# Keys stage strip by strip, skip product in the ordering stage, and a reciprocal by rows with a spreading product

### Which function is being tuned?

```python
def _mst_bfs_np(fm):                       # per image: L = 3136 tokens on a 4-connected grid
    nrm = np.linalg.norm(f, axis=1) + 1e-08
    cos = (f[e_u] * f[e_v]).sum(1) / (nrm[e_u] * nrm[e_v])
    wgt = np.exp(1.0 - cos)                # minimum spanning tree over these keys, then BFS order and parents
    ...
def _ln(x, w, b):
    mu = jnp.mean(x, -1, keepdims=True)
    var = jnp.mean((x - mu) ** 2, -1, keepdims=True)
    return (x - mu) * jax.lax.rsqrt(var + EPS) * w + b
def _layer(x, p, tree):
    xn = _ln(x, p['norm1_w'], p['norm1_b'])
    xz = xn @ p['in_proj_w'].T
    xs, z = jnp.split(xz, 2, axis=-1)
    ...                                    # 3x3 depthwise convolution
    u = jax.nn.silu(xs).reshape(Bn, L, D_IN)
    x_dbl = u @ p['x_proj_w'].T
    dts = jax.nn.softplus(x_dbl[..., :R] @ p['dt_proj_w'].T + p['dt_proj_b'])
    Bs, Cs = (x_dbl[..., R:R + 1], x_dbl[..., R + 1:R + 2])
    w = jnp.exp(dts * A)
    feat = dts * Bs * u
    Hh = _tree_scan(feat, w, bfs_idx, bfs_par)
    y = (Cs * Hh + p['Ds'] * u).reshape(Bn, HH, WW, D_IN)
    y = _ln(y, p['out_norm_w'], p['out_norm_b']) * jax.nn.silu(z)
    x = x + y @ p['out_proj_w'].T
    h = _ln(x, p['norm2_w'], p['norm2_b'])
    h = jax.nn.gelu(h @ p['fc1_w'].T + p['fc1_b'], approximate=False)
    return x + h @ p['fc2_w'].T + p['fc2_b']
```

### Which lines change?

In the keys stage the squares for lengths and for variances are taken in one interleaved order, strip by strip; each strip's root and reciprocal follow within the next strip's work. GpSimd scales strips 0 to 2, VectorE strip 3, and each strip is stored when it is scaled. The weights are loaded by the sync engine's queue after the rows, where ScalarE's queue issued them ahead of its first square. `make_taps` moves into strip 2. In the ordering stage VectorE multiplies `nat` by `Ds` before it is stored, and the same product leaves the output stage. In the output stage the variance is formed with tokens on partitions (four products with one column each), the root and the reciprocal work on 128 x 4 values, VectorE spreads them over a scaled identity of 128 x 4 x 128, a product with ones replicates them onto 96 partitions in `ps_v`, and VectorE multiplies that with the centred, weighted values which ScalarE has copied from `ps_c` to `cT`. New semaphores are declared for these steps.

```diff
+SQUARES = [("length", 0), ("var", 0), ("length", 1), ("var", 1), ("length", 2), ("var", 2), ("length", 3), ("length", 4),
+           ("var", 3)]
 def keys_stage(nc, s, layer):
...
                 sp.dma_start(rows[STRIP][p0:p0 + k, :, :], x_rows[p0 + 1:p0 + 1 + k, 0]).then_inc(s.rows_in[STRIP], 16)
+            s.load_weights(sp, layer)
             for j in range(STRIP):
-                sp.wait_ge(s.xn_ready, STRIP * base + j + 1)
+                if j < STRIP - 1:
+                    sp.wait_ge(s.xn_scaled, (STRIP - 1) * base + j + 1)
+                else:
+                    sp.wait_ge(s.xn_ready, base + 1)
                 sp.dma_start(xn_rows[:, j], rows[j][:, :, :]).then_inc(s.keys_stored, 16)
...
         def _(act):
-            s.load_weights(act, layer)
-            for j in range(STRIP + 1):
-                act.wait_ge(s.rows_in[j], 16 * (base + 1) * (B if j == STRIP else 1))
-                if j >= 1 or layer >= 1:
-                    act.wait_ge(s.squares_used, (2 * STRIP + 1) * base + j)
-                act.activation(squares[:, :, :], rows[j][:, :, :], ACT.Square).then_inc(s.squares_ready, 1)
+            def square(which, j):
+                spot = SQUARES.index((which, j))
+                last = (which, j) == ("var", STRIP - 1)
+                if which == "length":
+                    act.wait_ge(s.rows_in[j], 16 * (base + 1) * (B if j == STRIP else 1))
+                else:
+                    act.wait_ge(s.centred, STRIP * base + j + 1)
+                if not last and spot + len(SQUARES) * base > 0:
+                    act.wait_ge(s.squares_used, len(SQUARES) * base + spot)
+                act.activation((prod if last else squares)[:, :, :], rows[j][:, :, :], ACT.Square).then_inc(s.squares_ready, 1)
+            def deviation(j):
+                act.wait_ge(s.var_ready, STRIP * base + j + 1)
+                act.activation(var[:, j, :], var[:, j, :], ACT.Sqrt).then_inc(s.std_ready, 1)
+            square("length", 0)
+            for j in range(1, STRIP):
+                square("var", j - 1)
+                square("length", j)
+                deviation(j - 1)
+            square("length", STRIP)
+            square("var", STRIP - 1)
             act.wait_ge(s.n2_ready, base + 1)
             act.activation(n2[:, :, :], n2[:, :, :], ACT.Sqrt).then_inc(s.lengths_ready, 1)
-            for j in range(STRIP):
-                act.wait_ge(s.centred, STRIP * base + j + 1)
-                act.wait_ge(s.squares_used, (2 * STRIP + 1) * base + STRIP + 1 + j)
-                act.activation(squares[:, :, :], rows[j][:, :, :], ACT.Square).then_inc(s.squares_ready, 1)
-            act.wait_ge(s.var_ready, base + 1)
-            act.activation(var[:, :, :], var[:, :, :], ACT.Sqrt).then_inc(s.std_ready, 1)
+            deviation(STRIP - 1)
             act.wait_ge(s.weights_in, 16 * s.weight_loads * (base + 1))
             act.activation(s.w["exp_A"][:, :], s.w["exp_A"][:, :], ACT.Exp)
+        @block.gpsimd
+        def _(pool):
+            for j in range(STRIP - 1):
+                pool.wait_ge(s.inverse_ready, STRIP * base + j + 1)
+                pool.tensor_tensor(rows[j][:, :, :], rows[j][:, :, :], var[:, j, :].unsqueeze(2).to_broadcast([STRIPS, HW, C]),
+                                   ALU.mult).then_inc(s.xn_scaled, 1)
         @block.vector
...
             link(dve.memset(norms[:, :, :, :], 1.0))
-            for j in range(STRIP + 1):
-                dve.wait_ge(s.squares_ready, (2 * STRIP + 1) * base + j + 1)
-                ins = dve.tensor_reduce(n2[:, j, :], squares[:, :, :], AX.X, ALU.add)
-                ins.then_inc(s.squares_used, 1)
-            dve.wait_ge(s.squares_used, (2 * STRIP + 1) * base + STRIP + 1)
-            dve.nop().then_inc(s.n2_ready, 1)
+            def summed(which, j):
+                spot = SQUARES.index((which, j))
+                dve.wait_ge(s.squares_ready, len(SQUARES) * base + spot + 1)
+                out, src = (n2, squares) if which == "length" else (var, prod if j == STRIP - 1 else squares)
+                dve.tensor_reduce(out[:, j, :], src[:, :, :], AX.X, ALU.add).then_inc(s.squares_used, 1)
+                dve.wait_ge(s.squares_used, len(SQUARES) * base + spot + 1)
+            def variance(j):
+                summed("var", j)
+                ts(var[:, j, :], var[:, j, :], 1.0 / C, EPS, ALU.mult, ALU.add).then_inc(s.var_ready, 1)
+            def inverse(j):
+                dve.wait_ge(s.std_ready, STRIP * base + j + 1)
+                dve.reciprocal(var[:, j, :], var[:, j, :]).then_inc(s.inverse_ready, 1)
+                if j == STRIP - 1:
+                    dve.wait_ge(s.inverse_ready, STRIP * (base + 1))
+            def scale(j):
+                tt(rows[j][:, :, :], rows[j][:, :, :], var[:, j, :].unsqueeze(2).to_broadcast([STRIPS, HW, C]),
+                   ALU.mult).then_inc(s.xn_ready, 1)
             for j in range(STRIP):
+                dve.wait_ge(s.rows_in[j], 16 * (base + 1))
                 link(tt(prod[:, 0:HW - 1, :], rows[j][:, 0:HW - 1, :], rows[j][:, 1:HW, :], ALU.mult))
                 link(dve.tensor_reduce(dots[:, 0, j, 0:HW - 1], prod[:, 0:HW - 1, :], AX.X, ALU.add))
+                if j >= 1:
+                    variance(j - 1)
+                dve.wait_ge(s.rows_in[j + 1], 16 * (base + 1) * (B if j + 1 == STRIP else 1))
                 link(tt(prod[:, :, :], rows[j][:, :, :], rows[j + 1][:, :, :], ALU.mult))
                 link(dve.tensor_reduce(dots[:, 1, j, :], prod[:, :, :], AX.X, ALU.add))
+                if j >= 1:
+                    inverse(j - 1)
+                summed("length", j)
+                if j == 2:
+                    s.make_taps(dve, layer, link)
                 link(dve.tensor_reduce(mean[:, j, :], rows[j][:, :, :], AX.X, ALU.add))
                 link(ts(mean[:, j, :], mean[:, j, :], 1.0 / C, None, ALU.mult))
-                ins = tt(rows[j][:, :, :], rows[j][:, :, :],
-                         mean[:, j, :].unsqueeze(2).to_broadcast([STRIPS, HW, C]), ALU.subtract)
-                ins.then_inc(s.centred, 1)
+                tt(rows[j][:, :, :], rows[j][:, :, :],
+                   mean[:, j, :].unsqueeze(2).to_broadcast([STRIPS, HW, C]), ALU.subtract).then_inc(s.centred, 1)
                 dve.wait_ge(s.centred, STRIP * base + j + 1)
-                dve.wait_ge(s.squares_ready, (2 * STRIP + 1) * base + STRIP + 1 + j + 1)
-                dve.tensor_reduce(var[:, j, :], squares[:, :, :], AX.X, ALU.add).then_inc(s.squares_used, 1)
-            dve.wait_ge(s.squares_used, (2 * STRIP + 1) * (base + 1))
-            ts(var[:, :, :], var[:, :, :], 1.0 / C, EPS, ALU.mult, ALU.add).then_inc(s.var_ready, 1)
+            summed("length", STRIP)
+            dve.nop().then_inc(s.n2_ready, 1)
+            variance(STRIP - 1)
             dve.wait_ge(s.lengths_ready, base + 1)
...
             link(tt(norms[:, 1, :, :], n2[:, 0:STRIP, :], n2[:, 1:STRIP + 1, :], ALU.mult))
+            inverse(STRIP - 1)
+            scale(STRIP - 1)
             link(dve.reciprocal(norms[:, :, :, :], norms[:, :, :, :]))
...
             ts(dots[:, :, :, :], dots[:, :, :, :], -1.0, 1.0, ALU.mult, ALU.add).then_inc(s.keys_ready, 1)
-            dve.wait_ge(s.std_ready, base + 1)
-            link(dve.reciprocal(var[:, :, :], var[:, :, :]))
-            for j in range(STRIP):
-                tt(rows[j][:, :, :], rows[j][:, :, :],
-                   var[:, j, :].unsqueeze(2).to_broadcast([STRIPS, HW, C]), ALU.mult).then_inc(s.xn_ready, 1)
-            s.make_taps(dve, layer, link)
             dve.sem_clear(s.keys_step)
...
                     load(t + 2)
-                sp.wait_ge(s.nat_ready, first + t + 1)
-                sp.dma_start(nat_t[t], v["nat"][t % 3][:, :, :]).then_inc(s.nat_stored[t % 3], 16)
                 sp.wait_ge(s.feat_ready, first + t + 1)
...
                 sp.dma_start(wf_t[t], v["wf"][t % 2][:, :, :]).then_inc(s.wf_stored[t % 2], 16)
+                sp.wait_ge(s.skip_ready, first + t + 1)
+                sp.dma_start(nat_t[t], v["nat"][t % 3][:, :, :]).then_inc(s.nat_stored[t % 3], 16)
             sp.wait_ge(s.weights_blank, 5 * (layer + 1))
...
                 ins.then_inc(s.feat_ready, 1)
+                dve.wait_ge(s.feat_ready, first + t + 1)
+                tt(n[:, :, :], n[:, :, :], w["Ds"][:, :].unsqueeze(1).to_broadcast([128, OSUB, D_IN]), ALU.mult).then_inc(s.skip_ready, 1)
             for t in range(MIDWAY):
...
         yT = sb("yT", [HALF, 2, OTILE], 2)
-        x2T, sqT, stdT, xnT = sb("x2T", [C, OTILE], 3), sb("sqT", [C, OTILE], 2), sb("stdT", [C, OTILE], 2), sb("xnT_o", [C, OTILE], 2)
+        x2T, sqT, cT, xnT = sb("x2T", [C, OTILE], 3), sb("sqT", [C, OTILE], 2), sb("cT", [C, OTILE], 2), sb("xnT_o", [C, OTILE], 2)
+        inverse, spread = sb("inverse", [128, OSUB], 2), sb("spread", [128, OSUB, 128], 2)
         hT, x3T = sb("hT", [128, HPARTS, OTILE], 2), sb("x3T", [C, OTILE], 2)
...
```

(38 more changed lines are left out.)

### What did one profiled run look like?

How to read it: one execution, slowest core, us unless ns; L and a number is a source line. 1 busy time by engine, 2 the same in 40 slices (tenths; PEclk the granted TensorE clock), 3 DMA queues, 4 the chain that set the end, 5 groups by cost and what they waited for, 6 DMA issues and landing times. The chain is left out here.

```text
span 10084.7 us, 94535 instructions
## 1 busy us (share of the span) xinstructions
PE 6243.1 (62%) x23268; PEld 3723.0 (37%) x23268; DVE 6405.4 (64%) x11785; ACT 3637.8 (36%) x6466; POOL 3302.6 (33%) x3279
## 2 busy tenths in 40 slices
PE   0299996424444556881299996424444556776999
PEld 0144444313333333330144444313333333335776
DVE  4788993425555667885888972425555667997333
ACT  1121225633333334662121225634343334555211
POOL 0000004667777772000000004667777771001000
PEclk9999996555555557995699996555555558997999
DMA  4111115657776554332111115757776553333552
GB/s 128 58 42 39 45 43 169 231 137 211 216 211 145 145 128 111 117 104 54 59 46 34 45 44 178 231 133 214 217 214 141 144 127 106 104 103 95 112 109 62
DMA packets 799043, 1223.22 MB, mean 121 GB/s; under 512 B 293892, under 2 KB 640237, under 8 KB 783569
## 3 DMA queue, kind: packets, MB, share of 16 engines
q1 hardware_dynamic: 601324, 813.07, 27.1%
q0 software_dynamic: 162240, 366.93, 15.2%
q10 hardware_dynamic: 35253, 40.60, 1.5%
HBM read 693.69 MB, written 584.29 MB: 127 GB/s over the span
## 5 line engine op out<-in xcount | busy, mean ns | idle before, releaser
L619 PE MATMUL ps_c<-padded,taps 96*96 96x392 f32 x4608 | 1585.0, 503 | 29.1 <-ACT gate L660 29.1
L619 PEld LDWEIGHTS ps_c<-padded,taps 96*96 96x96 f32 x4608 | 755.1, 166 | 858.9 <-issue 756.5
L854 POOL MEMSET padding<- 128x2304 int32 x2 | 4.0, 2023 | 2416.5 <-POOLq L708 2416.5
L1059 PE MATMUL ps_coef_up<-ident,coef_up 128*96 128x128 f32 x1152 | 313.1, 427 | 669.3 <-ACT coef_up L1229 613.7
L1161 POOL DMA_INDIRECT mid_wf<-rows_up,rec_up x576 | 583.4, 1013 | 318.2 <-DVE rows_up L1199 170.8
L669 ACT ACTIVATE uT<-ps_c,w_conv_b 96x392 f32<-96x392 f32 x256 | 135.5, 578 | 1520.5 <-PE ps_c L619 1520.5
L1153 POOL DMA_INDIRECT wf_up<-mid_wf,rec_up x576 | 599.1, 1040 | 231.6 <-issue 153.6
L1300 POOL DMA_INDIRECT parents_down<-mid_hidden,rec_down x576 | 609.0, 1057 | 180.1 <-issue 128.4
L1309 POOL DMA_INDIRECT mid_hidden<-rows_down,rec_down x576 | 599.6, 1041 | 194.4 <-issue 166.8
L1059 PE MATMUL ps_base_down<-ident,base_down 128*96 128x128 f32 x1152 | 313.6, 427 | 552.3 <-DVE base_down L1355 552.3
L1193 DVE TENSOR_TENSOR_SCAN scanT_up<-coefT_up,scanT_up,ps_base_up 96x256 f32<-96x256 f32 x576 | 397.7, 730 | 359.5 <-PE ps_base_up L1059 338.8
(11 more groups left out here) (509 smaller groups left out, 15502.5 us busy)
## 6 DMA issues: line engine op xcount, KB each, us to landing
mid_wf<-wf_w_w SPq DMA_DIRECT2D x98, 1536.0 KB, 6.1
mid_sorted<-sorted_up SPq DMA_DIRECT2D x288, 384.0 KB
sorted_down<-mid_sorted SPq DMA_DIRECT2D x288, 384.0 KB
bands_gp<-mid_band_rows SPq DMA_DIRECT2D x48, 840.0 KB, 6.8
mid_gate<-gate ACTq DMA_DIRECT2D x128, 294.0 KB, 2.6
mid_uT<-uT SPq DMA_DIRECT2D x128, 294.0 KB
uT_w_w<-mid_uT SPq DMA_DIRECT2D x98, 384.0 KB
mid_nat<-nat_w_w SPq DMA_DIRECT2D x98, 384.0 KB, 7.1
```

The lines of the kernel that those rows point to most:

```text
L619: last = pe.matmul(f["ps_c"][slot][0:HALF, h, 0:TILE], s.taps[:, h * TAPS + tap, :], f["padded"][:, h, m * TROWS + tap // 3:m * TROWS + ta ...
L1059: last = pe.transpose(bank[0:HALF, h, j * 128:(j + 1) * 128], src[:, j, h * HALF:(h + 1) * HALF], s.ident[:, :])
```

### How long did it take before?

| | us |
|---|---|
| median of 3 runs | 10107.71 (10085.02 to 10110.64) |
| the profiled execution | 10086.55, span 10084.7 |
| keys stage of layer 1: first load issued, first square, next stage's first VectorE work | 63.87, 124.10, 405.71 |
| keys stage of layer 2: the same | 4590.19, 4649.64, 4930.01 |
| one turn of the output stage, layer 1 and layer 2 | 13.65, 15.32 |
| busy: TensorE, VectorE, ScalarE, GpSimd | 6243.1, 6405.4, 3637.8, 3302.6 |

### What did the forecast say?

The prediction took VectorE, starting late, to set the keys stage's time, and expected output turns of about 13.85 us from TensorE's work and waits. Its sum was 10107.7 - 200 + 10 - 72 = about 9845 us, range 9785 to 9925.

### What happened to the run time?

The edit saved 2.6% of the run time.

The changed kernel takes 9837.64 us (median of 3, 9831.97 to 9841.51) against 10107.71 us: a ratio of 0.9739, 95% interval 0.9716 to 0.9762.

What follows compares the result with a forecast made beforehand.

Steps and rivals of the forecast that it cites:

- its three other terms: Keys stages 200 us less in all, output stage 10 us more in layer 1 and 72 us less in layer 2.
- The keys stage, forecast as 100 us a layer: Keys stage: VectorE starts near 78 us, stage ends near 298 us instead of 405.7; 100 us off each layer.
- The ordering stage, forecast as unchanged: Ordering stage: VectorE idles 4.83 us a tile, so the 0.96 us skip product hides there.
- The output stage of layer 2, forecast as 72 us less: Output stage, layer 2: turns of about 13.85 us in place of 15.32, 49 x 1.47 = 72 us less.
- The output stage of layer 1, forecast as 10 us more: Output stage, layer 1: turns of about 13.85 us in place of 13.65, 49 x 0.2 = 10 us more.
- where 0.6 was allowed: Output stage: ScalarE's new copy delays the GELU that the shared bank waits for by up to 0.6 us.
- The strongest way to end slower: Keys and output stages: GpSimd products hold VectorE some 23 us each, turns 15.5 and 15.9 us; about 10165 us; slower 0.02.

### Why the forecast of 9845 us came out close, and which step of it was wrong

The forecast was 9845 us and the kernel took 9837.64. That it came out so close is luck: the forecast put the ordering stages at no change and they lost 50.9 us, and its three other terms together came out 48.3 us better than forecast. The main cause of the gain was named rightly: the two keys stages, 341.7 to 230.4 us and 339.7 to 231.3 us, 219.7 us of the 248.9 us by which the span fell.

- **The keys stage, forecast as 100 us a layer.** Measured 111.3 and 108.4 us. The mechanism is as forecast: VectorE starts at 75 us and not at 129, a whole strip takes 46.8 us (47 forecast, though the terms named for it add up to 46.2) and the four together 189.8 us with the weight taps in the third, one scaling of 5.76 us takes the place of four in 22.76, and the stage's end, forecast at 298 us, came at 294.4. The term was worked out as 107 us and then taken as 100, if GpSimd's scaling did not hold VectorE up. It hardly did: GpSimd's 9.18 us products run for the most part beside reductions, which keep their 5.75 us, and cost VectorE 3.4 us a layer in the weight taps alone. With only the weight loads put back on ScalarE's queue the stages took 261.8 and 262.3 us, so that queue is worth 31 us a layer. The other 80 us are the strip order: before, VectorE and ScalarE took turns over one `squares` buffer, 4.8 us of wait for each of four lengths (19 us) and four variances (19 us), and VectorE scaled all strips (17 us more). VectorE's first products run ahead of the squares (23 us), and with three strips stored on the way the gap between VectorE's last work and the next stage fell from 12.7 to 6.4 us. These add up to 85 us, and to 81 less the 3.4 us of the weight taps, against 80 measured.
- **The ordering stage, forecast as unchanged: wrong.** The step said that VectorE idles 4.83 us a tile, so that a 0.96 us product hides. VectorE did hide it. The stages still grew from 598.9 to 624.2 us and from 598.6 to 624.2 us, 50.9 us together, because they are bound by GpSimd's scatter and the product held that up. A scatter issue that begins during the product takes 1.67 us in place of 0.97. With the same product reading `Ds` from PSUM, at the same place and length, the stages took 599.7 and 596.8 us and the kernel 9780.5 us. That settles it: the product's second input from SBUF did it, not its work, nor the stores that moved with it. The Trainium skill, page "SBUF — State Buffer", section "Who interferes with whom", has the rule: a VectorE instruction with two SBUF inputs contends with a GpSimd instruction that reads SBUF, and one with at most one such input, outside its two-port modes, does not. The traces agree, 1.670 against 0.966 us, for an issue that takes its offsets from the SBUF tile `spot_int`.
- **The output stage of layer 2, forecast as 72 us less.** Measured 79.6 us, 73.6 of them in the first 43 turns, which went from 15.32 to 13.61 us in the mean (13.85 forecast). The cause was right: VectorE was the limit of a 15.32 us turn, and both the skip product (39.7 us, by a run with only the new reciprocal undone, 749.5 us) and the reciprocal (39.9 us) came off it. With both gone TensorE's order and ScalarE set the turn, so the parts don't add up for whoever does only one: with the new reciprocal in and the skip product back in this stage it took 712.9 us, 3.3 us more than now. So the new reciprocal without the moved product has 76.3 of the 79.6 us.
- **The output stage of layer 1, forecast as 10 us more: wrong in sign.** Measured 11.0 us less. The step was a turn of 13.85 us in place of 13.65. Most turns took 13.33 us. TensorE's wait of 1.27 us went, as said. Its work grew by 0.66 us, from 11.13 to 11.79: 0.86 us for the replicating product, as said, less 0.20 us in the products around it. And its wait for the shared bank, behind ScalarE's new copy, grew from 1.25 to 1.54 us, by 0.29 us where 0.6 was allowed: that is the term that was too large. What the forecast had no term for is TensorE's clock. In seven turns it was granted 0.50 of full speed for 3.4 us, and these turns took 15.03 us. So the mean turn is 13.60 us, and the first 45 turns gained 2.4 us (614.2 to 611.8). With the old second normalisation put back alone the clock stayed at 1.00 through these turns, so the spells came with the new form, in which TensorE works 11.79 of 13.33 us where it worked 11.13 of 13.65; how its work brings them on is not shown. The rest of the 11.0 us is at the stage's ends: 6.0 us in the last three turns, in which the clock was at 0.50 for 10.2 us before and for 3.4 us after, and 2.5 us ahead of the first store. That last stretch ranges from 56.5 to 61.6 us over the traces of six kernels, so its 2.5 us are not put down to the change.

Sum of the terms: forecast -200, 0, -72 and +10, that is -262 us; measured -219.7, +50.9, -79.6 and -11.0, that is -259.4 us in these stages.

The strongest way to end slower, in which each GpSimd product holds VectorE for 23 us and the turns grow to 15.5 and 15.9 us, did not happen in either half. The two engines do hold each other up, but it cost where it was not looked for, in the ordering stage, and in the other direction.

### What carries over to other kernels?

Idle time of the engine that gets new work is half of the question; the other half is what the engine that bounds the stage does meanwhile. Where that is GpSimd, issues of indirect DMAs included, look at each VectorE instruction beside it for two SBUF inputs, and put a small constant operand in PSUM: here that turned a loss of 51 us into none. Where TensorE fills most of a turn, read the granted clock turn by turn before a shorter turn is multiplied by their number: here 45 turns shorter by 0.32 us promised 14.4 us and gave 2.4. A queue's issue time counts as work of its engine: loads that nobody needs yet do not belong ahead of the first instruction of a chain. Here they cost 31 us a layer.

### What did the runs show of the hardware that was not expected?

- A 0.96 us VectorE product with two SBUF inputs costs a GpSimd indirect-DMA issue that begins within it 0.70 us (1.670 against 0.967 us). This was there before the change too, at the two products that feed the edge weights, and is left there in all runs.
- Not every VectorE instruction with two SBUF inputs does this. Issues that begin during the four products of 128 x 192 that form the features (1.40 us together, two SBUF tiles each) take 1.012 us on average in the changed kernel (98 issues), 0.045 us more than with nothing beside them. Why so little is open.
- A hold the other way shows too. In the changed kernel `make_taps` in strip 2 began at 197.33 us, while GpSimd's scaling ran from 191.76 for 9.18 us. Its 18 instructions took 8.78 us where they had taken 5.37 us; the first of them took 3.68 us, until 201.01, and GpSimd was done at 191.76 + 9.18 = 200.94. It is the same in layer 2 (first one at 4637.67 for 3.68 us, GpSimd done at 4641.28). The instructions have one tensor input each. The view (min, median and max duration in ns), and the two neighbours in the timeline:

```profile
L2326 DVE TENSOR_SCALAR taps<-ident,w_conv_w x36: 265/265/3676, 197.3 to 4646.2; 96x96 f32<-96x96 f32 x36
```

```profile
191.60 5.70 DVE L166 TENSOR_REDUCE n<-squares 112x56 f32<-112x5376 f32 x1
191.76 9.18 POOL L144 TENSOR_TENSOR rows<-rows,var 112x5376 f32<-112x5376 f32 x1 [37.61 <-DVE var L175]
197.33 8.78 DVE L2326 TENSOR_SCALAR taps<-ident,w_conv_w 96x96 f32<-96x96 f32 x18
```

- That GpSimd's scaling is what held that instruction is argued from these end times alone; no run moved `make_taps`.
- TensorE's granted clock fell from 1.00 to 0.50 for 3.4 us in seven turns of each output stage after TensorE's work in a turn had grown from 11.13 of 13.65 us to 11.79 of 13.33 us. In layer 1 four products that took 1.93 us took 3.44 us in the spell, and in both layers the turn took 1.70 us more. In the kernel before, and with the old second normalisation put back, the clock stayed at 1.00 through the same turns.
- A variance by four products with one column each keeps TensorE about as long as the one with 512 columns it replaced: 0.95 us against 1.02 us in the records.
